# A graph transformer of two layers on one core: last rows in one resident tile, raw weights asked for in another place, key context in another order and in fp32

**Profiler page.** The page is one execution under the profiler, slowest core; times in us unless marked ns, Lnnn a source line. Parts: engine busy times, 40 slices in busy tenths (PEclk is TensorE's granted clock), DMA queues, the critical chain, the costliest instruction groups (busy, mean ns, idle before and its releaser), DMA issues.

```text
span 1742.1 us, 19672 instructions
## 1 busy us (share of the span) xinstructions
PE 1517.5 (87%) x7209; PEld 1211.3 (70%) x7209; DVE 879.0 (50%) x1634; ACT 518.7 (30%) x1083; POOL 325.1 (19%) x223
## 2 busy tenths in 40 slices
PE   2788987799999789298999999998799999999993
PEld 2566775567878666177987877776577677788883
DVE  5622334587543422747642257569566733356562
ACT  2321122564110112322313322447344462301110
POOL 4000101001010021545010321021411024033422
PEclk9888998899999889599999999999699999899997
DMA  5000244201003453501220012100000001011102
GB/s 158 28 12 0 78 151 139 83 25 38 24 25 122 133 174 106 164 1 37 62 70 25 25 53 81 40 26 1 0 1 21 5 1 50 3 47 36 48 30 100
DMA packets 53263, 96.82 MB, mean 56 GB/s; under 512 B 5491, under 2 KB 13735, under 8 KB 52910
## 3 DMA queue, kind: packets, MB, share of 16 engines
q1 hardware_dynamic: 49566, 88.47, 15.3%
q0 software_dynamic: 3600, 7.03, 1.4%
HBM read 69.37 MB, written 26.11 MB: 55 GB/s over the span
## 4 chain that ended last, share of the span: by engine, by line
PE 70%; DVE 15%; DMA 6%; issue 4%; ACT 4%; DVEq 0%; SPq 0%; POOLq 0%; POOL 0%; ACTq 0%
PE PS L2447 15%; PE PS L2448 15%; PE PS L2449 15%; PE PS L3045 4%; PE PS L2697 3%; PE PS L2698 3%; PE PS L2634 2%; PE PS L2856 2%; PE PS L2873 2%; DVE chmax L2336 1%; DVE LNS L1632 1%; PE PS L3024 1%; PE PS L2711 1%; DMA out_dram<-xm 1%; DMA x_t<-in_x_dram 1%
## 5 line engine op out<-in xcount | busy, mean ns | idle before, releaser
L3045 PE MATMUL PS<-P,VX 125*128 125x250 f32 (+3 forms) x352 | 126.9, 443 | 0.0
L2336 DVE TENSOR_REDUCE chmax<-PS 125x1 f32<-125x500 f32 (+2 forms) x144 | 76.0, 547 | 59.4 <-PE PS L2978 29.5
L1594 ACT ACTIVATE P<-PS 125x250 f32<-125x250 f32 (+3 forms) x176 | 73.6, 431 | 97.8 <-PE PS L3034 57.9
L2711 PE MATMUL PS<-y_hi,AT 125*125 125x512 f32 x200 | 82.3, 412 | 2.4 <-DVE y_lo L2264 2.4
L2978 PE MATMUL PS<-KA,QA 128*125 128x500 f32 (+2 forms) x144 | 76.0, 558 | 9.5 <-DVE chmax L2336 4.5
L2712 PE MATMUL PS<-y_lo,AT 125*125 125x512 f32 x200 | 81.3, 407 | 0.0
L3024 PE MATMUL PS<-QA,KA 128*125 128x250 f32 (+1 forms) x176 | 78.0, 443 | 2.0 <-ACT P L1594 2.0
L933 POOL TENSOR_TENSOR WA_hi<-WA_was,zero 128x2048 fp32r<-128x2048 f32 x6 | 22.0, 3674 | 309.1 <-PE PS L2634 109.4
L1375 ACT ACTIVATE hE_was<-PS,cols 128x500 f32<-128x500 f32 (+1 forms) x48 | 29.2, 609 | 160.1 <-PE PS L2449 160.1
L2010 DVE SCALAR_TENSOR_TENSOR acc<-PS,gate,acc 125x512 f32<-125x512 f32 x70 | 52.6, 751 | 42.0 <-PE PS L2449 41.9
L1178 ACT ACTIVATE LNS<-LNS 125x1 f32<-125x1 f32 x50 | 10.1, 203 | 198.0 <-DVE LNS L1634 198.0
(11 more groups left out here) (509 smaller groups left out, 4331.2 us busy)
## 6 DMA issues: line engine op xcount, KB each, us to landing
mW_was<-in_L_ffn_W_dram SPq DMA_DIRECT2D x16, 512.0 KB, 4.0
x_t<-in_x_dram SPq DMA_DIRECT2D x20, 250.0 KB
y_slots<-ysl SPq DMA_DIRECT2D x17, 256.0 KB, 2.0
W2all<-in_L_ffn_W_dram SPq DMA_DIRECT2D x8, 512.0 KB
W1all<-in_L_ffn_W_dram SPq DMA_DIRECT2D x8, 512.0 KB
x_mixed<-x_t SPq DMA_DIRECT2D x10, 250.0 KB
x_rows<-xnS SPq DMA_DIRECT2D x10, 250.0 KB
x_two<-X SPq DMA_DIRECT2D x10, 250.0 KB
```

The source lines that it names most:

```text
L1594: drain(act.activation(P[g % NP][:, off:w], bank(key)[0:TILE, off:w], ACT.Exp), key)
L2336: ins = dve.tensor_reduce(chmax[:, a, i, q:q + 1], bank(key)[0:TILE, 0:piece_width(i, q)], AX_X, ALU.max)
L2711: pe.matmul(out_, a, p.hi[:, j, :], start=(j == 0), stop=False)
L3045: ins = pe.matmul(o[:, off:w], VX[:, b, j, DH * a:DH * a + 2 * DH], P[g % NP][:, off:w], start=(j == 0), stop=(j == last_key(c)))
```

**Old kernel.**

| what | value |
|---|---|
| time, median of 3 | 1747.68 us |
| profiled execution, its time / its span | 1743.86 / 1742.1 us |
| TensorE (PE) matmuls, busy | 1517.5 us, 87% |
| VectorE (DVE) / ScalarE (ACT) / GpSimd (POOL), busy | 50% / 30% / 19% |
| share of PE in the chain of work that ended last | 70% |
| normalizing stage, 40 to 87 us: PE / DVE busy, granted clock | 33.17 / 29.45 us, 0.88 |
| key stage, 87 to 190 us: PE busy in its five stretches | 14.00 + 18.43 + 21.37 + 13.94 + 17.86 us of 103 |
| granted clock in these stretches | 0.90, 0.93, 0.87, 0.92, 0.91 |
| fp32 matmuls of 250 columns (L3045), mean of one, pipelined | 443 ns |
| 512-column matmuls of `mm3` in the chain, one step | 0.43 us in 106.8 to 110.4, 0.23 us in 1690 to 1704 |
| split of one row's `xn` in the chain at 41.5 us | 0.64 us ACT, then 0.69 us DVE |

**Reference program.**

```python
xn = _layernorm(x, axis=-1)
q = x @ Wq.T; k = x @ Wk.T; v = x @ Wv.T          # x here is xn
q = softmax(q, axis=-1) * dim ** (-0.5)
k = softmax(k, axis=-2)                            # over the 1250 rows
context = einsum('bnd,bne->bde', k, v)
x = einsum('bnd,bde->bne', q, context) + x
return x @ W1.T @ W2.T + x
...
# layer 1, last step: a mixture of 8 experts, added to its input
out = einsum('bned,bne->bnd', eo, gate)
x = x + out
```

**Change tried.** Four things are edited. The last rows of layer 1 lie in one resident tile `X3`, loaded in four parts ahead of the experts, and each row is stored when its last addition is done. In the mixed stage `store_transpose`, which asks for the next raw weight and stores the transposed one, stands ahead of the wait for the row. The normalized rows are kept in fp32 (`xn32`), without hi and lo, and so are the transposed exponentials (`ek32`): the sum over rows is 10 plain fp32 matmuls. The key loop issues, for block b, its transposes, block b-1's `c1t`, block b+1's keys, block b-1's `cx`, and then block b's sum; the last `c1t` and `cx` stand behind the first query tile.

```diff
...
-        xn = Pair("xn", [125, NT, D], S[0], SLOT)
+        xn32 = at("xn32", [125, NT, D], F32, S[0])
...
-        xnf = [at(f"xnf{r}", [125, D], F32, T0 + 4096 + 2048 * r) for r in range(2)]
...
-        ek = Pair("ek", [125, NT, 128], A0 + 26432)
+        ek32 = at("ek32", [125, NT, 128], F32, A0 + 26432)
...
-        xm = [at(f"xm{r}", [125, D], F32, S[1] + 2048 * r) for r in range(WIDE)]
+        X3 = at("X3", [125, NT, D], F32, S[1])
...
             for i in range(NT + 1):
                 if i < NT:
                     load_raw(1)
                     load_edges()
                 if i >= 1:
-                    carried(sp, ("mo", i - 1))
-                    sp.dma_start(xav[i - 1], xt_[(i - 1) % 2][:]).then_inc(x_out[(i - 1) % 2], 16)
-
                     for _, name, ib in torch_after(i - 1):
                         if ib == FB - 1:
                             store_transpose(names.index(name))
+                    carried(sp, ("mo", i - 1))
+                    sp.dma_start(xav[i - 1], xt_[(i - 1) % 2][:]).then_inc(x_out[(i - 1) % 2], 16)
+
...
+            for r, part in enumerate(PARTS):
+                t0, t1 = part[0], part[-1] + 1
+                sp.dma_start(X3[:, t0:t1, :], xfp[:, t0:t1, :]).then_inc(x_in[r], 16)
             load_experts(1, L1_ffn_W1, L1_ffn_W2)
             outv = out.rearrange("(t p) d -> t p d", p=TILE)
-            stream("xm1", "xa3", xfv, outv, xm, lambda i: carried(sp, ("eo", 1, 7, i)))
+            for i in range(NT):
+                r, n = out_no[("xm1", i)]
+                carried(sp, ("eo", 1, 7, i))
+                sp.dma_start(outv[i], X3[:, i, :]).then_inc(x_out[r], 16)
...
                 carried(pool, ("eo", s, 6, i))
-                x_landed(pool, (("xm0", "xm1")[s], i))
-                pool.tensor_tensor(xm[i % WIDE][:], xm[i % WIDE][:], acc[:, i, :], ALU.add).then_inc(x2_sum, 1)
+                x_landed(pool, ("xm1", i))
+                pool.tensor_tensor(X3[:, i, :], X3[:, i, :], acc[:, i, :], ALU.add).then_inc(x2_sum, 1)
...
                     ln_sqrt(0, i + 1)
-                if i < NT:
-                    act.wait_ge(ln_xnf, i + 1)
-                    act.activation(xn.hi[:, i, :], xnf[i % 2][:], ACT.Copy).then_inc(ln_hi, 1)
...
+            for b in range(FB):
+                if b > 0:
+                    completed(act, ("c1", b - 1))
+                for q in range(3):
+                    n = min(4, NT - 4 * q)
+                    key = ("kt", b, q)
+                    completed(act, key)
+                    drain(act.activation(ek32[:, 4 * q:4 * q + n, :],
+                                         bank(key)[0:TILE, 0:128 * n].rearrange("p (t d) -> p t d", t=n), ACT.Copy), key)
+                if b > 0:
+                    c1_turned(b - 1)
                 if b + 1 < FB:
                     k_exp(b + 1)
-                if b < FB:
-                    for q in range(3):
-                        n = min(4, NT - 4 * q)
-                        key = ("kt", b, q)
-                        hi(key, ek.hi[:, 4 * q:4 * q + n, :],
-                           bank(key)[0:TILE, 0:128 * n].rearrange("p (t d) -> p t d", t=n))
-                    if b > 0:
-                        completed(act, ("c1t", b - 1))
-                    completed(act, ("c1", b))
-                    drain(act.activation(c1f[:], bank(("c1", b)), ACT.Copy), ("c1", b))
-                    hi(("c1t", b), c1[b % 2].hi[:], bank(("c1t", b)).rearrange("p (c d) -> p c d", c=FB))
                 if b > 0:
-                    carried(act, ("cx", b - 1))
-                    act.activation(ctxp.hi[:, b - 1, :], cxt[:], ACT.Copy).then_inc(cx_hi, 1)
+                    context_hi(b - 1)
+                completed(act, ("c1", b))
+                if b > 0:
+                    completed(act, ("c1t", b - 1))
+                drain(act.activation(c1f[:], bank(("c1", b)), ACT.Copy), ("c1", b))
+            c1_turned(FB - 1)
 
             def q_exp(i):
                 act.wait_ge(q_max, i + 1)
...
                 if i < NT:
-                    if i >= 2:
-                        completed(dve, ("xt", 0, i - 2))
-                        dve.wait_ge(ln_lo, i - 1)
-                    ln_norm(0, i, xt_[i % 2][:], xnf[i % 2][:])
-                    dve.wait_ge(ln_hi, i + 1)
-                    dve.tensor_tensor(xn.lo[:, i, :], xnf[i % 2][:], xn.hi32[:, i, :], ALU.subtract)\
-                        .then_inc(ln_lo, 1)
+                    ln_norm(0, i, xt_[i % 2][:], xn32[:, i, :])
...
+                link(dve.tensor_reduce(cols[:, 24 + b:25 + b], cols[:, o_ + 4:o_ + 7], AX_X, ALU.add))
+                link(dve.reciprocal(cols[:, 28 + b:29 + b], cols[:, 24 + b:25 + b]))
                 if b + 1 < FB:
                     k_maxs(b + 1)
-                if b < FB:
-                    for q in range(3):
-                        n = min(4, NT - 4 * q)
-                        key = ("kt", b, q)
-                        lo(key, ek.lo[:, 4 * q:4 * q + n, :],
-                           bank(key)[0:TILE, 0:128 * n].rearrange("p (t d) -> p t d", t=n),
-                           ek.hi32[:, 4 * q:4 * q + n, :])
-
-                    o_ = 8 * (b % 2)
-                    for c in range(3):
-                        carried(dve, ("k", b, c))
-                    link(dve.tensor_reduce(cols[:, 24 + b:25 + b], cols[:, o_ + 4:o_ + 7], AX_X, ALU.add))
-                    link(dve.reciprocal(cols[:, 28 + b:29 + b], cols[:, 24 + b:25 + b]))
-                    lo(("c1t", b), c1[b % 2].lo[:], bank(("c1t", b)).rearrange("p (c d) -> p c d", c=FB),
-                       c1[b % 2].hi32[:])
                 if b > 0:
-
-                    key = ("cx", b - 1)
-                    completed(dve, key)
-                    if b > 1:
-                        dve.wait_ge(cx_ready, b - 1)
-                    drain(dve.tensor_scalar(cxt[:], bank(key), cols[:, 27 + b:28 + b], float(D) ** -0.5,
-                                            ALU.mult, ALU.mult), key)
-                    dve.wait_ge(cx_hi, b)
-                    dve.tensor_tensor(ctxp.lo[:, b - 1, :], cxt[:], ctxp.hi32[:, b - 1, :], ALU.subtract)\
-                        .then_inc(cx_ready, 1)
+                    context(b - 1)
+            c1_low(FB - 1)
 
             def q_maxs(i):
...
             pe.wait_ge(const_ready, 1)
             for i in range(NT):
...
+                for cb in range(FB):
+                    ins = pe.transpose(o[:, blk(cb)], c1f[:, blk(cb)], ident[:])
+                done(ins, ("c1t", b))
+
+            def context_product(b):
+                carried(pe, ("c1t", b))
+                product(("cx", b), opened(("cx", b)), [(of(c1[b % 2], al, cb, al), of(G, al, cb, al)) for cb in range(FB)])
+
             k_block(0)
-            for b in range(FB + 1):
+            pe.wait_ge(ln_xnf, NT)
+            for b in range(FB):
+                k_turned(b)
+                if b > 0:
+                    c1_turned(b - 1)
                 if b + 1 < FB:
                     k_block(b + 1)
-                if b < FB:
-                    for c in range(3):
-                        carried(pe, ("k", b, c))
-                    for q in range(3):
-                        o = opened(("kt", b, q))
-                        for t in range(min(4, NT - 4 * q)):
-                            ins = pe.transpose(o[0:TILE, blk(t)], kT[b % 2][:, blk(4 * q + t, TILE)], ident[:])
-                        done(ins, ("kt", b, q))
-                    for q in range(3):
-                        carried(pe, ("kt", b, q))
-                    pe.wait_ge(ln_lo, NT)
-                    product(("c1", b), opened(("c1", b)),
-                            [(of(ek, al, i, al), of(xn, al, i, al)) for i in range(NT)])
-                    carried(pe, ("c1", b))
-                    o = opened(("c1t", b))
-                    for cb in range(FB):
-                        ins = pe.transpose(o[:, blk(cb)], c1f[:, blk(cb)], ident[:])
-                    done(ins, ("c1t", b))
                 if b > 0:
-                    carried(pe, ("c1t", b - 1))
-                    product(("cx", b - 1), opened(("cx", b - 1)),
-                            [(of(c1[(b - 1) % 2], al, cb, al), of(G, al, cb, al)) for cb in range(FB)])
+                    context_product(b - 1)
+                for q in range(3):
+                    carried(pe, ("kt", b, q))
+                o = opened(("c1", b))
+                for i in range(NT):
+                    ins = pe.matmul(o, ek32[:, i, :], xn32[:, i, :], start=(i == 0), stop=(i == NT - 1))
+                done(ins, ("c1", b))
 
             def edge_columns():
...
 
             q_tile(0)
-            pe.wait_ge(cx_ready, FB)
+            c1_turned(FB - 1)
...
                     mm3(o, of(xnT, al, kb, blk(i, TILE)), of(MI, al, kb, al), kb == 0, False)
                 carried(pe, ("qt", i))
+                if i == 0:
+                    pe.wait_ge(cx_ready, FB)
                 for b in range(FB):
```

(118 more changed lines are left out.)

**Outcome.** Faster: a run takes 2.7% less time than it did.

The changed kernel takes 1700.6 us (median of 4 runs, 1698.16 to 1702.41) against 1747.58 us of the kernel before in the same comparison (4 runs, 1744.81 to 1749.61): a ratio of 0.9732, 95% interval 0.9715 to 0.9748, 47 us less. The forecast was 1701 us.

What follows compares the result with a forecast made beforehand. The prediction took three stretches (end, mixed stage, key stage) to be bound by waits, not TensorE's work. Savings of 20, 9 and 11 us, plus 7 in the normalizing stage, gave 1747.7 - 47 = 1700.7 us, predicted as 1701, between 1686 and 1716.

Steps and rivals of the forecast that it cites:

- The end, 20 us forecast: End of layer 1: with resident rows the last store lands 5 to 8 us after issue, ending at 1721 to 1724.
- the old ring: End of layer 1, four row buffers: each store takes about 8 us and holds back the next load.
- The way to a slower time: End: ten stores one after another at 7.7 us each, ending at 1782; kernel about 1761 us; chance of slower 0.02.
- The mixed stage, 9 us forecast: Mixed stage: raw weights asked for earlier save 9 of TensorE's 13.7 us of waits; SyncE still awaits an older store.
- The key stage, 11 us forecast: Key stage: waits for split exponentials, 14.5 us, are filled with other products; net 11 us less.
- Its items, 14.5 - 4 - 4 x 2 + 4 x 1.8: Key stage: waits filled, less first block's uncovered exponentials, less 2 us per block for fp32 sums, plus low-clock loss regained.
- The normalizing stage, 7 us forecast: Normalizing stage: each row's split, 0.64 + 0.69 us, leaves a loop TensorE awaits for 30.3 us; 7 us less.

**Why the prediction was right, and which of its terms were off.**

The forecast was 1701 us by a sum of four terms, 20 + 9 + 11 + 7 = 47 us. The change measured 47 us in the medians (1700.6 after 1747.58, ratio 0.9732) and 43.8 in the two profiled executions, in which alone the terms can be read. The stretches that would gain were named rightly, but that the sum came out to a microsecond is in part luck: by the profiles two terms were 8.7 us too large (the end by 5.2, the normalizing stage by 3.5), two were 5.5 us too small (the mixed stage with the start of the edge stage by 4.4, the key stage by 1.1), and the 3.2 us between medians and profiles made up the rest.

The main cause of the gain is that three stretches bound by transfers or by waits of TensorE were made shorter: 14.8 us at the end, 13.4 in and behind the mixed stage and 12.1 in the key stage. The normalizing stage gave 3.5 more. The remaining stretch took 1381.7 us in both profiled executions; as it varies by several us from run to run, the agreement to 0.1 us is chance.

*The end, 20 us forecast, 14.8 measured; here a step of the forecast failed.* The forecast took the old end for a chain: each store takes about 8 us and holds back the next load, so without loads the last store lands 5 to 8 us after its issue. What bound the end was a rate. In both traces the transfers of 125 rows run at a plateau of 127 GB/s, with 0.3 of the DMA engines' time used, while in stretches with 1 MB transfers over 128 partitions slices of 3 us reach 370 to 398 GB/s. Seventeen tiles of 256,000 bytes at 127 GB/s are 34 us, ten are 20 us: the resident tile gained the 7 loads, 1.79 MB, 14.1 us by that rate. The queue of ten stores remained, and the last landed 11.0 us after its issue. Two runs show it. With the old ring put back but every tile cut into 112 and 13 rows, the end took 22.0 us, with whole tiles 38.4. With resident rows and cut stores it took 15.2 us instead of 23.5 (the kernel 1692.98 us, by its ratio not clear of the change). So the 8 us of a store in the chain of waits was the shared rate, and the resident tile was one of two ways to the same gain. The Trainium skill, "DMA: Bandwidth & Descriptors", section "Why a DMA increments its semaphore by 16 and not by 1", says that a transfer issued from SyncE is spread over the largest number of engines, at most 16, that divides the slowest dimension of both its sides, which for 125 rows is 5; the share of 0.3 in these traces agrees (5 of 16 is 0.31), and with the cut tiles the share of 0.67 is above what 5 engines could reach. The packet counts fit it too: 5 small packets for a whole tile, 16 + 13 for a cut one.

*The way to a slower time* was that the ten stores would go one after another at 7.7 us each, 77 us. They did not: their 2.56 MB went at the same 127 GB/s, 2.0 us a store, about 20 us.

*The mixed stage, 9 us forecast, 11.2 measured, with 2.2 more at the start of the edge stage.* The mechanism was right: TensorE's waits of 8.4 and 5.3 us for raw weights went to none, since the request no longer stands behind the wait for the row. With the late request and store put back alone the stretch from the first query transpose to the edge stage's first count took 132.6 us instead of 115.6 and the kernel 1717.15 us. The term was too small because it was cut to 9 of these 13.7 us for a wait of SyncE ahead of the request, which in the changed kernel cost TensorE nothing. It also left out the store of the turned weight, which moves with the request: ScalarE had waited 14.5 us for these stores in the kernel before, and 0.8 after; what that alone was worth no run separates.

*The key stage, 11 us forecast, 12.1 measured.* The four waits for split exponentials (14.5 us) were filled, the first block's exponentials are a new wait of 2.9 us (4 forecast), the fp32 sum takes 8.59 us against 30 x 0.23 = 7 (9 against 7 forecast), and the granted clock rose from 0.90 to 1.00, as the forecast counted on. Two things in the forecast's working were wrong without harm. Its items, 14.5 - 4 - 4 x 2 + 4 x 1.8, add up to 9.7 us and not to 11. And its 9 us rest on a row of 443 ns taken for one fp32 matmul of 250 columns: that row is a mean over four widths (250 columns alone are 382 ns), and the trace shows two rows for each fp32 matmul (80 for the 40 of the new sums), so its nearness to 8.59 is luck.

Which part of the change did it was left open there and is shown now: mainly the order. With the fp32 sum in the old order the stage took 102.5 us, in the new order 94.7. With the split sum in the new order it took 91.6 us, against 106.8 in the old, and the whole kernel 1699.05 us, no different from the change. The new order is thus worth 7.8 us with the fp32 sum and 15.2 with the split one; the fp32 form gained 4.3 us in the old order and loses 3.1 in the new, which its 3.6 us in the stage ahead make up for.

In the chain of the changed kernel the first sum follows block 1's keys without a gap, and its twenty steps (two for each fp32 matmul) go at 0.43 us:

```profile
100.86 0.12 PE PS L2456
100.98 8.59 PE PS L2576 x20
109.56 1.09 PE PS L2548 x10
110.66 0.44 PE PS L2555 x4
```

*The normalizing stage, 7 us forecast, 3.5 measured.* The forecast took the split, 1.33 us a row, off the rows that TensorE awaits (five waits). Its waits for them did not shrink (30.3 us before, 30.8 after), and with the split put back the stage was 3.6 us longer, less than three rows' worth. What the forecast underrated is how far the loads hold the rows. VectorE's waits for these loads in the stage, before and after (total, times, longest in us):

```profile
DVE LNS L1632 <- DMA x_t<-in_x_dram: 16.9, 6, 5.1
```

```profile
DVE LNS L1646 <- DMA x_t<-in_x_dram: 27.0, 8, 5.4
```

Of the 13.3 us that ten rows no longer spend on the split, 10.1 went into waiting for loads; with the split put back these waits were 17.4 us. VectorE began each of the first eight rows within 0.8 us of where it had been (the eighth at 52.5 us after 52.1), and the last two 0.9 and 3.0 us earlier, at 59.5 and 70.3 us: the term should have counted the last few rows only.

**What to carry to other kernels.**

When a store in the chain of waits takes 8 us, first read the GB/s of that stretch and the DMA engines' busy share: a plateau at a fraction of what other transfers reach is a rate, and here both cutting the tile and moving fewer bytes shortened the stretch, the first with the order of the waits as it was. When a sequencer asks for a load behind a wait that the load doesn't need, look at everything that moves with the request, stores and those who wait for them too. Before changing the form of a product to lose a wait, see whether another block's work fits into the wait: here the new order shortened the key stage with either form of the sum.

**What the runs showed of the hardware.**

Transfers of 125 rows of 2 KB, several of them queued, moved 127 GB/s together, 17 tiles of loads and stores as well as 10 of stores. Over the whole end of the same ring it was 113 GB/s with whole tiles and 198 with tiles cut into 112 and 13 rows, with the DMA engines 0.67 busy instead of 0.31.

A VectorE operation whose median is 0.49 us took 3.54 us in the changed kernel, just while a GpSimd fill ran. VectorE's row and then GpSimd's (start, us):

```profile
173.91 3.54 DVE L1743 TENSOR_SCALAR qe<-qe,cols 125x512 f32<-125x512 f32 x1
```

```profile
173.95 3.22 POOL L971 MEMSET AT<- 125x3750 f32 x1 [6.67 <-DVE ctx_lo L1716]
```

It ended 0.28 us after the fill (177.45 against 177.17), and TensorE waited 3.1 us for its result, where it had waited 0.3 before. Beside GpSimd's weight split in the kernel before, `qe` took 1.18 us and the next addition, of two tiles in SBUF, 5.10 us. Not every operation is held up: `qT_lo`, one of whose inputs lies in PSUM, took 0.68 us beside the same split (277.70 us, the split's first half from 275.77 to 279.37). The Trainium skill, "Advanced Engine Details and Errata", section "VectorE Performance Modes", says that VectorE's second SBUF port is shared with GpSimd, and that GpSimd's instructions and VectorE's two-port ones block each other. The long rows agree, but no row shows which of them ran in a two-port mode, and no run here moved the fill to see the wait go.
